# Routed FFN: up products of five of eight experts placed among the steps of the router

### What does this kernel compute?

```python
def _L1_ffn_ref(x, gate_w, expert_bias, shared_w1, shared_w2, routed_w1, routed_w2):
    def _ffn(x, w1, w2):
        x1, x2 = jnp.split(x @ w1, 2, axis=-1)
        return x1 * jax.nn.silu(x2) @ w2
    ...
    capacity = max(1, int(1.0 * T / E_r))
    shared_sum = jax.vmap(_ffn, in_axes=(None, 0, 0))(flat_x, shared_w1, shared_w2).sum(0)
    aff = jax.nn.sigmoid(flat_x @ gate_w + expert_bias)
    _, topk_idx = jax.lax.top_k(aff, 2)
    mask = (topk_idx[:, :, None] == jnp.arange(E_r)[None, None, :]).any(axis=1)
    _, sel_idx = jax.lax.top_k(jnp.where(mask, aff, -1.0).T, capacity)
    kept = jnp.take_along_axis(mask.T, sel_idx, axis=1)
    w = jnp.where(kept, jnp.take_along_axis(aff.T, sel_idx, axis=1), 0.0)
    out = jax.vmap(_ffn)(flat_x[sel_idx], routed_w1, routed_w2)
    routed_sum = jnp.zeros_like(flat_x).at[sel_idx].add(out * w[:, :, None])
    return (shared_sum + routed_sum).reshape(B, S, D)
...
x = x + 0.5 * _L1_ffn_ref(_layernorm(x, axis=-1), ...)   # before and after the mamba stage
```

### What was edited?

The up steps of the first 20 units (five experts) are cut into halves, the gate products first and the value products second, and issued among the router's steps: one half ahead of the turning of the logits, five ahead of the turning of the asked affinities, two ahead of the rounds, three after the count matmul of each round but the last, one after that of the last and one after the matmuls that count ties, the last three after the kept weights were turned. Their hidden values are kept in a buffer of their own until the weights are there. VectorE makes the multiplications of these units between its router steps and after the counts of each round. They use three pairs of PSUM banks in turn. After the router a plan mixes the 12 late up steps with the 32 down steps, one or two of the stored ones for each up, on four output banks. All loops over rounds and experts are written out. The first expert's weights are loaded and split earlier, the table of the sigmoid is loaded right after the square root, the threshold and the passed trials share a tile so that one reduction does for a reduction and a maximum, and a few small tiles are set ahead of the logits.

```diff
-    def act(self, act, logits=None, beside=None):
+    def act(self, act, logits=None, beside=None, after_std=None):
         act.wait_ge(self.s_var, 1)
         act.activation(self.std[:, :], self.mv[:, :, 1], ACT.Sqrt, bias=self.c["eps"][:, 0:1]).then_inc(self.s_std, 1)
+        if after_std:
+            after_std()
...
+    E1 = 5
+    EARLY = E1 * NBLK
+    UNITS = EX * NBLK
     with ExitStack() as ctx:
         pool = Pools(nc, ctx, stage, FIRST_STAGE_SEM)
         xT = Split(pool, "xT", [P, KD, N])
-        norm = NormAll(pool, x, psum, consts, pool.sb("xn", [P, 2, TB * D]), xT)
+        kept_h = Split(pool, "kept_hiddenT", [P, E1, N])
+        SB = 3
+        work = pool.sb("silu_and_hidden", [P, 2 * SB, BLK])
+        sil, hidden_f = work[:, 0:SB, :], work[:, SB:, :]
+        norm = NormAll(pool, x, psum, consts, work[:, 0:4, :].rearrange("p (i b) c -> p i (b c)", i=2), xT)
...
+        pL, pT, pC = logits.out, psum[2], psum[3]
+        pO = psum[0:4]
+        EARLY_PAIRS = [(4, 6), (5, 7), (0, 1)]
+        LATE_PAIRS = EARLY_PAIRS[0:2]
+        def pair(u):
+            return EARLY_PAIRS[u % 3] if u < EARLY else LATE_PAIRS[(u - EARLY) % 2]
+        def user_before(u):
+            users = [v for v in range(u) if pair(v) == pair(u)]
+            return users[-1] if users else None
+        def hT(u):
+            e, blk = u // NBLK, u % NBLK
+            cols = slice(blk * BLK, (blk + 1) * BLK)
+            if u < EARLY:
+                return kept_h.hi[:, e, cols], kept_h.lo[:, e, cols]
+            return late_h.hi[:, u % 2, :], late_h.lo[:, u % 2, :]
+        def late_plan():
+            stored = list(range(EARLY))
+            plan, downs = [], []
+            def down(u):
+                plan.append(("down", u))
+                downs.append(u)
+            def down_stored(following):
+                u = [v for v in stored if (not downs or v % NBLK != downs[-1] % NBLK) and v % NBLK != following][0]
+                stored.remove(u)
+                down(u)
+            down_stored(None)
+            down_stored(None)
+            for i in range(UNITS - EARLY):
+                u = EARLY + i
+                plan.append(("up", u))
+                if i:
+                    down(u - 1)
+                some = 1 + i % 2
+                for k in range(some):
+                    down_stored(u % NBLK if k == some - 1 else None)
+            down(UNITS - 1)
+            assert not stored and len(downs) == UNITS
+            assert all(p % NBLK != q % NBLK for p, q in zip(downs, downs[1:]))
+            return plan, {u: i for i, u in enumerate(downs)}
+        PLAN, DOWN_AT = late_plan()
+        BEFORE_TURN, BEFORE_ASKED, BEFORE_ROUNDS, A_ROUND = 1, 5, 2, 3
...
-                def hidden_lo(n, k):
-                    pl.wait_ge(s_hh, n * UNITS + k + 1)
-                    take_rest(pl, hT.lo[:, k % 2, :], hidden_f[:, k % 2, :], hT.hi[:, k % 2, :]).then_inc(s_hT, 1)
-                cut(0, 0)
-                steps(pl, hidden_lo, cut)
+                    take_rest(pl, w2.lo[:, e, :], raw_w2[j][:, :], w2.hi[:, e, :]).then_inc(s_cl[j], 1)
+                def hidden_lo(u):
+                    pl.wait_ge(s_hh, u + 1)
+                    hi, lo = hT(u)
+                    take_rest(pl, lo, hidden_f[:, u % SB, :], hi).then_inc(s_hT, 1)
+                cut(0)
+                cut(1)
+                for u in range(UNITS):
+                    hidden_lo(u)
+                    e = u // NBLK + 1
+                    if u % NBLK == 0 and 2 <= e < EX:
+                        cut(e)
...
+                def cut(e):
+                    j = e % 2
+                    act.wait_ge(s_w1[j], e // 2 * 16 + 16)
+                    act.wait_ge(s_w2[j], e // 2 * 16 + 16)
+                    if e >= 2:
+                        act.wait_ge(s_h, (e - 1) * NBLK)
+                    act.copy(w1[j].hi[:, :, :], raw_w1[j][:, :, :]).then_inc(s_ch[j], 1)
+                    act.copy(w2.hi[:, e, :], raw_w2[j][:, :]).then_inc(s_ch[j], 1)
+                def first_weights():
+                    act.activation(warm[:, :], consts["eps"][:, :], ACT.Sigmoid)
+                    cut(0)
                 act.wait_ge(s_w, 64)
                 act.wait_ge(s_gz, 1)
                 act.copy(wgate.hi[:, :, :], raw_gate[:, :, :]).then_inc(s_gh, 1)
-                norm.act(act, logits)
-                def cut(n, j):
-                    act.wait_ge(s_w1[j], n * 16 + 16)
-                    act.wait_ge(s_w2[j], n * 16 + 16)
-                    if not isinstance(n, int) or n > 0:
-                        act.wait_ge(s_o, (n * UNITS - UNITS + (j + 1) * NBLK) * 2)
-                    act.copy(w1[j].hi[:, :, :], raw_w1[j][:, :, :]).then_inc(s_ch[j], 1)
-                    act.copy(w2[j].hi[:, :], raw_w2[j][:, :]).then_inc(s_ch[j], 1)
-                cut(0, 0)
+                norm.act(act, logits, after_std=first_weights)
+                cut(1)
                 act.wait_ge(s_lc, 1)
                 act.activation(aff[:, :, :], aff[:, :, :], ACT.Sigmoid).then_inc(s_af, 1)
-                def unit(n, k):
-                    first = isinstance(n, int) and n == 0 and k < 2
-                    act.wait_ge(s_h, n * UNITS + k + 1)
-                    if not first:
-                        act.wait_ge(s_hf, n * UNITS + k - 1)
-                    act.activation(sil[:, k % 2, :], pV[k % 2][:, :], ACT.Silu).then_inc(s_si, 1)
-                    act.wait_ge(s_hf, n * UNITS + k + 1)
-                    if not first:
-                        act.wait_ge(s_o, (n * UNITS + k - 1) * 2)
-                    act.copy(hT.hi[:, k % 2, :], hidden_f[:, k % 2, :]).then_inc(s_hh, 1)
-                steps(act, unit, cut)
+                def silu(u):
+                    act.wait_ge(s_g, u + 1)
+                    if u >= SB:
+                        act.wait_ge(s_hf, u - SB + 1)
+                    act.activation(sil[:, u % SB, :], psum[pair(u)[1]][:, :], ACT.Silu).then_inc(s_si, 1)
+                def hidden_hi(u):
+                    act.wait_ge(s_hf, u + 1)
+                    if u >= EARLY + 2:
+                        act.wait_ge(s_o, 2 * DOWN_AT[u - 2] + 2)
+                    act.copy(hT(u)[0], hidden_f[:, u % SB, :]).then_inc(s_hh, 1)
+                def next_weights(u):
+                    e = u // NBLK + 1
+                    if u % NBLK == 1 and 2 <= e < EX:
+                        cut(e)
+                for u in range(EARLY):
+                    silu(u)
+                    next_weights(u)
+                    if u:
+                        hidden_hi(u - 1)
+                hidden_hi(EARLY - 1)
+                for u in range(EARLY, UNITS):
+                    silu(u)
+                    next_weights(u)
+                    hidden_hi(u)
...
             def _(pe):
-                def up(n, k):
-                    j, blk = k // NBLK, k % NBLK
-                    if blk == 0:
-                        pe.wait_ge(s_cl[j], n * 2 + 2)
-                    if not (isinstance(n, int) and n == 0 and k < 2):
-                        pe.wait_ge(s_hf, n * UNITS + k - 1)
-                    for bank, c in ((pH[k % 2], 0), (pV[k % 2], 1)):
-                        for kk in range(KD):
-                            ins = matmul_split(pe, bank[:, :], w1[j][:, kk, c * F:(c + 1) * F],
-                                               xT[:, kk, blk * BLK:(blk + 1) * BLK], kk == 0, kk == KD - 1)
-                    ins.then_inc(s_h, 1)
-                def down(n, k):
-                    j = (k % UNITS) // NBLK
-                    pe.wait_ge(s_hT, n * UNITS + k + 1)
+                def half(h):
+                    u, c = h // 2, 1 - h % 2
+                    e, blk = u // NBLK, u % NBLK
+                    j = e % 2
+                    if c == 1:
+                        if blk == 0:
+                            pe.wait_ge(s_cl[j], e // 2 * 2 + 2)
+                        if u < 2:
+                            pe.wait_ge(logits.s_c, NBLK - 1 + u)
+                        if user_before(u) is not None:
+                            pe.wait_ge(s_hf, user_before(u) + 1)
+                    bank = psum[pair(u)[c]]
+                    for kk in range(KD):
+                        ins = matmul_split(pe, bank[:, :], w1[j][:, kk, c * F:(c + 1) * F],
+                                           xT[:, kk, blk * BLK:(blk + 1) * BLK], kk == 0, kk == KD - 1)
+                    ins.then_inc(s_g if c == 1 else s_h, 1)
+                def down(u):
+                    q = DOWN_AT[u]
+                    if q == 0:
+                        pe.wait_ge(s_hf, EARLY - 2)
+                    if q == 1:
+                        pe.wait_ge(s_wt, 2)
+                    pe.wait_ge(s_hT, u + 1)
+                    hi, lo = hT(u)
                     for h in range(2):
-                        if not (isinstance(n, int) and n == 0 and k == 0):
-                            pe.wait_ge(s_x, (n * UNITS + k) * TB - 2 + 2 * h)
+                        if q >= 2:
```

(178 more changed lines are left out.)

9 lines of the change are left out of this document (3 added, 6 removed).

### What does the profiler show before the change?

How to read it: one execution, slowest core, us unless ns; L and a number is a source line. 1 busy time by engine, 2 the same in 40 slices (tenths; PEclk the granted TensorE clock), 3 DMA queues, 4 the chain that set the end, 5 groups by cost and what they waited for, 6 DMA issues and landing times. The chain is left out here.

```text
span 2706.4 us, 38755 instructions
## 1 busy us (share of the span) xinstructions
PE 2288.7 (85%) x11844; PEld 1674.6 (62%) x11844; DVE 1774.9 (66%) x3656; ACT 1168.6 (43%) x2343; POOL 1164.4 (43%) x1011
## 2 busy tenths in 40 slices
PE   5999969999999999999699993896677786776498
PEld 3776658888888888888477762783232232323287
DVE  4334257777676777775533326557999989898654
ACT  4333135555554555554432312233545555553132
POOL 4122245666565665663411220342654727274043
PEclk8999979999999999999799997897898889988699
DMA  2000010000000000000100000000000000000001
GB/s 97 1 1 1 1 55 1 3 11 9 1 13 2 9 1 1 1 1 1 66 1 1 1 1 20 18 12 26 0 0 0 0 0 0 0 0 13 12 18 37
DMA packets 26107, 29.88 MB, mean 11 GB/s; under 512 B 5697, under 2 KB 23361, under 8 KB 25938
## 3 DMA queue, kind: packets, MB, share of 16 engines
q1 hardware_dynamic: 25938, 27.73, 3.2%
HBM read 25.63 MB, written 2.10 MB: 10 GB/s over the span
## 5 line engine op out<-in xcount | busy, mean ns | idle before, releaser
L1818 POOL TENSOR_TENSOR mamba_state_times_C<-mamba_state,mamba_C_on_all 128x512 f32<-128x512 f32 x256 | 324.0, 1268 | 299.5 <-DVE mamba_state L2090 288.5
L2090 DVE TENSOR_TENSOR_SCAN mamba_state<-banks,mamba_last_state,mamba_state_input 128x512 f32<-128x512 f32 x256 | 324.4, 1272 | 4.1 <-ACT banks L1954 4.1
L1327 POOL TENSOR_SCALAR attn_prob<-attn_prob,attn_inv_row_sum,attn_step_gate 128x256 f32<-128x256 f32 (+7 forms) x256 | 210.5, 823 | 253.6 <-DVE attn_inv_row_sum L1642 251.3
L1847 PE MATMUL banks<-mamba_state_times_C,all_ident 128*128 128x512 f32 x512 | 290.1, 699 | 28.0 <-POOL mamba_state_times_C L1818 26.1
L103 POOL TENSOR_TENSOR gffn_hiddenT_lo<-gffn_gate_up,gffn_hiddenT_hi 128x512 fp32r<-128x512 f32 x88 | 113.5, 1289 | 444.8 <-ACT gffn_hiddenT_hi L686 444.8
L1553 ACT CAST attn_probT_hi<-banks 128x512 fp32r<-128x512 f32 (+3 forms) x384 | 172.2, 484 | 235.1 <-PE banks L1441 235.1
L1954 ACT ACTIVATE banks<-mamba_delta,mamba_A 128x512 f32<-128x512 f32 x256 | 177.1, 693 | 163.0 <-DVE mamba_state L2090 162.7
L103 DVE TENSOR_TENSOR attn_probT_lo<-banks,attn_probT_hi 128x512 fp32r<-128x512 f32 (+3 forms) x384 | 200.0, 548 | 57.8 <-ACT attn_probT_hi L1553 55.8
L1635 DVE TENSOR_REDUCE attn_row_max<-banks 128x1 f32<-128x256 f32 (+7 forms) x256 | 192.0, 750 | 66.0 <-PE banks L1432 65.4
L1847 PEld LDWEIGHTS banks<-mamba_state_times_C,all_ident 128*128 128x128 f32 x512 | 103.9, 222 | 177.1 <-POOL mamba_state_times_C L1818 103.4
L1545 ACT ACTIVATE attn_prob<-banks,attn_minus_max 128x256 f32<-128x256 f32 (+7 forms) x256 | 192.3, 751 | 38.9 <-DVE attn_minus_max L1637 38.3
(11 more groups left out here) (378 smaller groups left out, 6617.6 us busy)
## 6 DMA issues: line engine op xcount, KB each, us to landing
rffn_w<-in_f_w SPq DMA_DIRECT2D x16, 256.0 KB, 2.7
gffn_raw_w<-in_f_gate_proj_w SPq DMA_DIRECT2D x2, 1408.0 KB, 6.3
gffn_raw_w<-in_f_up_proj_w SPq DMA_DIRECT2D x2, 1408.0 KB, 9.2
gffn_raw_w<-in_f_down_proj_w SPq DMA_DIRECT2D x2, 1408.0 KB, 6.6
all_x<-in_x SPq DMA_DIRECT2D x1, 2048.0 KB, 8.3
attn_wq<-in_at_wq SPq DMA_DIRECT2D x4, 512.0 KB, 4.0
attn_wo<-in_at_wo SPq DMA_DIRECT2D x4, 512.0 KB, 4.0
rffn_w<-in_f_w SPq DMA_DIRECT2D x16, 128.0 KB, 2.5
```

What stands on the lines that cost most here:

```text
L1327: pl.tensor_scalar(pr, pr, rden[:, n:n + 1], step_gate[:, b, i, h:h + 1], ALU.mult, ALU.mult).then_inc(s_sp, 1)
L1818: pl.tensor_tensor(hc[:, j % 4, :], h[:, j % 4, :], call[:, j // C % 2, :], ALU.mult).then_inc(s_hc, 1)
L1847: pe.matmul(bankY[j % C][:, :], consts["ident"][:, :], hc[:, j % 4, :], start=False, stop=True, skip_group_check=True).then_inc(s_y, 1)
L2090: dve.tensor_tensor_scan(h[:, j % 4, :], bankA[j % 2][:, :], inp[:, j % 4, :], last[:, j % C, bass.ds(pp * G + j // C, 1)], ALU.mult, ALU. ...
```

### How fast was the old version?

| | us |
|---|---|
| time, median of 3 runs | 2710.19 (2709.78 to 2713.29) |
| span of the profiled execution | 2706.4 |
| PE busy (share of the span) | 2288.7 (85%) |
| PEld busy | 1674.6 (62%) |
| DVE busy | 1774.9 (66%) |
| ACT busy | 1168.6 (43%) |
| POOL busy | 1164.4 (43%) |

### Faster or slower?

Run time went down by 3.2%.

The kernel with the change takes 2624.2 us (median of 4 runs, 2622.9 to 2625.2) against 2710.2 us before: 0.968 of the time, 95% interval 0.967 to 0.970. That is 86 us less; the spans of the two profiled executions differ by 83.1 us.

The account below looks back on a forecast made before the run. TensorE was taken to bound the units and the filled rounds, VectorE's chain the old rounds. Per stage 50 - 8.5 - 6 + 4.4 = 40, less 1, gave about 39 us, 78 for two: 2632 us, range 2616 to 2654.

Parts of the forecast that it names:

- the bound behind the search: In both routed stages TensorE sets the end while the units run, busy 34.98 of 35 us there.
- 50 us for 36 halves of 1.40 us: Eighteen more up steps move ahead of the kept weights or close to them: 50 us less after the search.
- 4.4 us for the low clock after the search and the wait ahead of the last down step: Given back per stage behind the search: 2.4 us of low clock and some 2 us of waiting.
- the price of the filled rounds: In the search, a round grows from 3.55 to about 4.4 us, bound by TensorE; 10 rounds cost 8 to 9 us.
- 7 us for the halves around the rounds and for a wait on the kept weights: Ahead of the rounds and around the kept weights: about 6 us longer path, plus 1 us waiting on the kept chain.
- The three terms together: Per routed stage: 50 - 8.5 - 6 + 4.4 = 40, less 1, about 39 us; 78 us for two.
- the strongest way to lose: In the search, GpSimd's splitting doubles every 3.55 us round; with down-step delays, about 2724 us; slower by over 0.2%: 0.03.
- additions would hold the down steps up: After the search, additions delay each of the 32 down steps by 0.6 us, 19 us a stage; part of the losing case.
- forecast about 3.3: In a round, VectorE's chain takes about 3.3 us, losing a small step and the loop's turn, and still fits.

### Why was the prediction right?

The main cause of the gain is TensorE work done inside waits that already existed. The two routed stages search a threshold in ten rounds, and TensorE idled for nearly all of it (5.0 busy us of 41 at a granted clock of 0.56). The change issues up products there: 41.2 busy of 43 us at 1.00. With only the halves in and just after the rounds moved back behind the kept weights, the kernel took 2678.3 us against 2713.5 of the kernel before on the same chip, a ratio of 0.986 where the whole change reaches 0.968. So over half of the gain (27.5 of 41.8 us in the last stage) hangs on the filled rounds.

Point by point, for one stage:

- The prediction took TensorE as the bound behind the search and read the worth of moved work at its full price: 50 us for 36 halves of 1.40 us, and 4.4 us for the low clock after the search and the wait ahead of the last down step. The stretch from the first down step to the last addition fell by 54.7 us, from 135.5 to 80.9. In it TensorE went from 0.93 to 1.00 of its clock in the first 35 us, and the one wait of 2.0 us for the last split hidden values is gone.
- It took the price of the filled rounds from TensorE's work: three halves and the count matmul, 4.4 us, so 8 to 9 us more for the rounds. The round is 4.33 us in the trace and nine of them cost 7.0 us more in the last stage, 5.0 in the other, where the round before took 3.77 us and not the 3.55 that the forecast used for both. It priced ten such rounds, though the change fills nine; that is 0.85 us too much. That TensorE sets the round of three halves was shown by taking a third of its work away: with two halves a round most rounds took 3.20 us.
- It booked 7 us for the halves around the rounds and for a wait on the kept weights, without rows for the parts. The sum came out at 5.9 us, but not as booked: the asked affinities came 2.1 us later and the first count matmul 2.1 us sooner after them, and 5.2 us lie between the last count and the first down step. That the sum fits is luck in part: it rested on an estimate, and in the other stage the parts were others still: nothing at the asked affinities, 6.8 us behind the last count.
- The three terms together are 39 us forecast and 41.8 us measured, 78 and 84.4 us for two stages by the traces, 86 us by the times.
- It named GpSimd's work beside VectorE's counts as the strongest way to lose. The counts did not stretch: a count took 343 ns in the median, before 342. With most of GpSimd's work in the search left out the rounds stayed at 4.32 to 4.33 us. Short steps of the chain between the counts did stretch, but with three halves a round TensorE was later still.
- It feared that additions would hold the down steps up. They would have with one pair of output banks instead of two: the stretch behind the search then grew by 10.7 us a stage and the kernel took 2650.6 us. With two pairs no down step waited.

What the prediction did not see is that the third half of a round buys little. Written out and with one step less, VectorE's chain takes 2.97 us alone (3.55 before, forecast about 3.3), and two halves nearly fill it: the round then takes 3.20 us in seven of nine rounds. There the third half adds 1.12 us of round for 1.40 us of work moved. In the two others VectorE's shift of the trial bits ran beside GpSimd's splitting and took 0.85 us instead of 0.17; these rounds took 3.88 us, and the third half adds only 0.45. With two halves the stage was 2.2 us longer (168.6 against 166.4 us), which the times didn't resolve (ratios 0.969 and 0.968, with overlapping intervals).

Without the filled rounds the last stage took 193.9 us, still 14.3 less than the 208.2 before. Of these 14.3 us, 4.8 are the shorter rounds; that part isn't used in the full change, where TensorE sets the round. The four further halves ahead of the rounds are worth 5.6 us at 1.40 each, and the wait ahead of the last down step 2.0 us. The other 1.9 us were not taken apart. How the shorter round divides between the loop written out and the step left out was not tried, and neither were the earlier loads of the first weights and of the sigmoid's table. Even without halves in the rounds the stretch up to the asked affinities was 0.7 us longer than before.

### What carries over to other kernels?

Look for a serial chain of small steps on one engine during which the bound engine of the next stretch idles, and move independent work of that engine into it in pieces that together fit a round's wait; price each piece by what it takes out behind, less what it adds to the round. The first pieces are almost free, and once the round is full a further piece wins only the difference (here 0.28 of 1.40 us in most rounds). Products kept for later come in runs, and then the buffers behind the bound engine must be deeper: a second pair of output banks was worth 10.7 us a stage here.

### What did the runs show of the hardware?

GpSimd lengthened some of the VectorE instructions that ran beside its own, and not others. In the last stage of the kernel after, this stands in the timeline (start us, us):

```profile
2475.93 0.96 DVE L1106 TENSOR_TENSOR rffn_equal<-rffn_equal,rffn_lower_index 128x784 f32<-128x784 f32 x1
2476.91 1.29 POOL L103 TENSOR_TENSOR rffn_kept_hiddenT_lo<-rffn_silu_and_hidden,rffn_kept_hiddenT_hi 128x512 fp32r<-128x512 f32 x1 [3.22 <-ACT rffn_kept_hiddenT_hi L988]
2476.92 2.11 DVE L1109 TENSOR_TENSOR rffn_equal<-rffn_equal,rffn_above 128x784 f32<-128x784 f32 x1
```

VectorE's addition of two SBUF tiles began 0.01 us after GpSimd's instruction of 1.29 us and took 2.11 us; in the other routed stage the same instruction took 0.98 us. The same happened to `asked` (1.21 us against 0.28), to the two steps of `kept` (1.05 and 1.24 us; in the run without halves in the rounds 0.35 and 0.29), and to the steps that make a round's trials (0.17 up to 0.99 us). The counts, which read one SBUF tile, took 341 to 350 ns throughout, and the multiplications with one operand in PSUM 0.66 to 0.69 us. The Trainium skill, "SBUF — State Buffer", section "Who interferes with whom", says that a VectorE instruction with two inputs in SBUF contends with a GpSimd instruction that reads SBUF, and that the port pair they share is an exclusive lock. The rows above agree: 2.11 less 0.98 is 1.13 us, about the length of GpSimd's instruction.

Two inputs in SBUF are not the only case. The shift of the trial bits reads one small SBUF tile and took 0.17 us as a rule, but 0.60 and 1.29 us in two rounds of the kernel after and 0.85 us in two rounds of the run with two halves. Each time it ended within 0.03 us of an instruction of GpSimd that ran beside it. A step of seven elements in a serial chain can so cost as much as a whole instruction of GpSimd.

After the wait for the kept weights the clock was at its lower level for a while in some stages and not in others. In the run with two output banks the matmuls of 512 columns stood 0.23 us apart at first when TensorE came out of its 1.96 us of waiting for the kept weights, 0.43 us apart from 2545.9 to 2548.5 us, and 0.23 us apart again from 2548.8 on: 0.43 us is the lower of the two clock levels, 1.2 GHz, and 0.23 us the upper, 2.4 GHz. In the last stage of the kernel after, the same place ran at a granted clock of 1.00, and in its first routed stage at 0.84 (stretch 1707 to 1718 us). The waits were the same (1.96, 1.96 and 1.98 us), and so was TensorE's work from the last count matmul to the wait; what decided is not shown. The cost was 1.5 us where the clock fell: 11.6 us from the last count to the first down step instead of 10.1.
